# Two fused attentions: turning heads in 32x32 blocks on VectorE instead of with TensorE transposes and ScalarE copies

**Profile.** How to read it: one execution, slowest core, us unless ns; L and a number is a source line. 1 busy time by engine, 2 the same in 40 slices (tenths; PEclk the granted TensorE clock), 3 DMA queues, 4 the chain that set the end, 5 groups by cost and what they waited for, 6 DMA issues and landing times. The chain is left out here.

```text
span 892.0 us, 22133 instructions
## 1 busy us (share of the span) xinstructions
PE 735.9 (83%) x7941; PEld 571.1 (64%) x7941; DVE 606.4 (68%) x1583; ACT 422.3 (47%) x861; POOL 421.5 (47%) x560
## 2 busy tenths in 40 slices
PE   0659899999999999999864898866699888539994
PEld 0235566666667777777653787854467666439993
DVE  3765667777766666677469888867557777647774
ACT  0454555555554444444344566650466666124442
POOL 0336012222226776766820777730555687825551
PEclk9979999999999999999875899996799999659996
DMA  5830000000000000000000111140700000122216
GB/s 170 253 124 1 1 2 1 2 3 1 2 3 1 3 19 14 14 14 14 19 13 3 49 54 55 52 27 0 217 2 2 8 17 20 40 72 74 62 50 189
DMA packets 38222, 37.19 MB, mean 42 GB/s; under 512 B 4851, under 2 KB 30440, under 8 KB 38116
## 3 DMA queue, kind: packets, MB, share of 16 engines
q1 hardware_dynamic: 31204, 24.28, 9.2%
q0 software_dynamic: 4800, 9.40, 4.5%
q10 hardware_dynamic: 2112, 2.10, 0.7%
HBM read 26.76 MB, written 9.46 MB: 41 GB/s over the span
## 5 line engine op out<-in xcount | busy, mean ns | idle before, releaser
L832 DVE TENSOR_REDUCE attend_negmax<-ps 128x4 f32<-128x1024 f32 (+1 forms) x128 | 139.8, 1092 | 91.3 <-PE ps L569 90.8
L755 ACT ACTIVATE attend_prob<-ps 128x1024 f32<-128x1024 f32 (+1 forms) x128 | 110.6, 864 | 160.3 <-PE ps L586 160.0
L569 PE MATMUL ps<-attend_key,attend_query 32*128 32x256 f32 (+2 forms) x1024 | 124.8, 360 | 7.5 <-DVE attend_negmax L832 7.4
L586 PE MATMUL ps<-attend_query,attend_key 32*128 32x256 f32 (+2 forms) x1024 | 127.1, 343 | 0.0
L569 PEld LDWEIGHTS ps<-attend_key,attend_query 32*128 32x128 f32 x1024 | 79.5, 184 | 48.1 <-issue 46.4
L1817 POOL DMA_INDIRECT sums_xs<-table,sums_source x79 | 77.1, 976 | 56.8 <-DVE sums_source L1750 33.0
L578 PE MATMUL ps<-attend_maxT,pick 32*128 32x256 f32 (+2 forms) x512 | 100.2, 387 | 0.5 <-ACT attend_prob L755 0.5
L1535 PE MATMUL ps<-sums_xT,sums_own 128*128 128x128 f32 x632 | 84.2, 280 | 0.0
L1535 PEld LDWEIGHTS ps<-sums_xT,sums_own 128*128 128x128 f32 x632 | 78.5, 195 | 0.0
L586 PEld LDWEIGHTS ps<-attend_query,attend_key 32*128 32x128 f32 x1024 | 77.9, 185 | 0.3
L506 POOL TENSOR_SCALAR attend_rstd<-attend_spread 128x2 f32<-128x2 f32 x32 | 7.4, 231 | 142.5 <-DVE attend_spread L882 142.5
(11 more groups left out here) (356 smaller groups left out, 1764.2 us busy)
## 6 DMA issues: line engine op xcount, KB each, us to landing
w<-in_L_ffn_w SPq DMA_DIRECT2D x1, 4096.0 KB, 27.7
expert_xs<-slots SPq DMA_DIRECT2D x39, 64.5 KB, 1.8
x<-in_x ACTq DMA_DIRECT2D x4, 512.0 KB, 8.0
table<-rows SPq DMA_DIRECT2D x16, 128.0 KB
experts<-in_L_ffn_W SPq DMA_DIRECT2D x1, 2048.0 KB, 8.5
experts<-in_L_ffn_W SPq DMA_DIRECT2D x4, 512.0 KB, 10.3
rows<-outputs SPq DMA_DIRECT2D x8, 256.0 KB, 5.1
out<-expert_result SPq DMA_DIRECT2D x8, 256.0 KB, 2.6
```

The lines of the kernel that those rows point to most:

```text
L569: return nc.tensor.matmul(ps[:, SCORE + i, at:at + width], query[rows, n % 3, a * 128:(a + 1) * 128], key[rows, n % 3, odd, from_:from_ + ...
L586: return nc.tensor.matmul(ps[:, KEY_SCORE + i, at:at + width], key[rows, n % 3, odd, b * 128:(b + 1) * 128], query[rows, n % 3, from_:from ...
L755: nc.scalar.activation(of_pair(t // 4, t % 4)[:, :, 0:wide], ps[:, KEY_SCORE:KEY_SCORE + 2, 0:wide], ACT.Exp).then_inc(prob_ready, 1)
L832: last = nc.vector.tensor_reduce(out=negmax[:, s // 4 % 2, :, r:r + 2, odd].rearrange("p a r -> p r a"), in_=ps[:, SCORE:SCORE + 2, 0:2 * ...
```

**Old kernel.**

| | us |
|---|---|
| median of three runs | 893.64 (893.03 to 894.10) |
| profiled execution | 893.71 |
| its span | 892.0 |
| before the stage `attend` | about 79 |
| scores of `attend`, 128 slots | 79 to 426 |
| drain of `attend` | to about 453 |
| PE / DVE / ACT / POOL busy | 735.9 / 606.4 / 422.3 / 421.5 |

**Computes.**

```python
# full attention, 8 heads of 16, over the 256 tokens of an image
q, k, v = jnp.split(qkv, 3, axis=-1)
attn = jnp.einsum('bihd,bjhd->bijh', q, k) * scale
attn = jax.nn.softmax(attn, axis=2)
out = jnp.einsum('bijh,bjhd->bihd', attn, v).reshape(bs, n, HEADS * D)
out = out @ W_last.T + b_last + xt
...
# window attention, 8 heads of 16, each query sees itself and the 63 tokens before it
attn = jax.nn.softmax(scores, axis=-1)
out = jnp.einsum('bhnqk,bhnkd->bhnqd', attn, v2)
return attn @ Wo.T
```

**Patch.** The bank HEADS is read by VectorE itself with a transpose that turns each 32x32 block in place: column 32k + i on partition 32r + d goes to partition 32r + i, column 32k + d. Since a pair of heads with its sum fits 32 partitions, every token's values and its sum are then on one partition (`headsT`). One reciprocal and one multiplication follow, and a second block transpose gives `normedT` directly. The four and two TensorE transposes and the two ScalarE copies of an image go; the odd keys move from VectorE to ScalarE, right behind the even ones; and the slots of VectorE's work are dealt anew: `take_values` goes from j = 0 to j = 1, the old `normalise` at j = 1 is split into `invert_sums` (j = 1) and `normalise` (j = 2), and the two turns are at j = 0 and j = 3.

```diff
-        heads = sb("heads", [128, 2, 2, 128])
-        recip = sb("recip", [128, 16])
-        normed = sb("normed", [128, 2, 128])
+        headsT = sb("headsT", [128, 2, 8, 32])
+        recip = sb("recip", [128, 2, 8])
+        normed = sb("normed", [128, 8, 32])
...
# TensorE
                     if n >= 1:
                         pe.wait_ge(query_ready, n)
                         pe.wait_ge(odd_ready, n)
+                    if n >= 1:
+                        pe.wait_ge(vaug_ready, n)
...
                         if n >= 1:
-                            pe.wait_ge(heads_ready, n)
+                            pe.wait_ge(heads_turned, n)
...
                 def turn_rows(n):
                     pe.wait_ge(rows_ready, n + 1)
-                    pe.wait_ge(normed_ready, min(2 * n + 6, 2 * COUNT))
+                    if n >= 1:
+                        pe.wait_ge(rowsT_ready, n)
...
                         if runs(n - 4):
                             project_out(n - 4)
-                        if runs(n - 3):
-                            turn_heads(n - 3)
...
                             turn_rows(n - 5)
-                        if runs(n - 3):
-                            turn_normed(n - 3)
...
# ScalarE
+                def take_odd(n):
+                    key_scale = key_scales[:, windowed(n)]
+                    nc.scalar.activation(key[:, n % 3, 1, :], ps[:, PROJECT, N:2 * N], ACT.Identity,
+                                         scale=key_scale[:, 1:2], bias=key_scale[:, 3:4]).then_inc(odd_ready, 1)
...
-                    if j == 0 and runs(n - 3):
-                        take_heads(n - 3)
                     if j == 3 and runs(n + 1):
                         take_query(n + 1)
                         take_even(n + 1)
+                        take_odd(n + 1)
                     if 0 <= s - LAG < SLOTS:
                         exponential(s - LAG)
...
                             take_rows(n - 5)
-                        if runs(n - 3):
-                            take_normed(n - 3)
...
# VectorE
+                def turn_heads(n):
+                    dve.wait_ge(weighted, 2 * n + 2)
+                    if n >= 1:
+                        dve.wait_ge(normed_ready, n)
+                    nc.vector.transpose(headsT[:].rearrange("p g k d -> p (g k d)"), ps[:, HEADS, :])\
+                        .then_inc(heads_turned, 1)
+
+                def invert_sums(n):
+                    dve.wait_ge(heads_turned, n + 1)
+                    nc.vector.reciprocal(recip[:], headsT[:, :, :, 16]).then_inc(recip_ready, 1)
+
                 def normalise(n):
...
+                    nc.vector.tensor_tensor(normed[:].rearrange("p k (g d) -> p g k d", g=2), headsT[:, :, :, 0:16],
+                                            recip[:, :, :, None].to_broadcast([128, 2, 8, 16]), ALU.mult)\
+                        .then_inc(normed_ready, 1)
+
+                def turn_normed(n):
+                    dve.wait_ge(normed_ready, n + 1)
+                    if n >= 1:
+                        dve.wait_ge(out_projected, n)
+                    nc.vector.transpose(normedT[:].rearrange("p a n -> p (a n)"),
+                                        normed[:].rearrange("p k c -> p (k c)")).then_inc(normedT_ready, 1)
...
                     if j == 0:
+                        if runs(n - 3):
+                            turn_heads(n - 3)
+                        if runs(n - 4):
+                            add_out(n - 4)
+                    if j == 1:
                         if runs(n):
                             take_values(n)
+                        if runs(n - 3):
+                            invert_sums(n - 3)
+                    if j == 2:
+                        if runs(n - 3):
+                            normalise(n - 3)
                         if runs(n - 4):
-                            add_out(n - 4)
-                    if j == 1 and runs(n - 3):
-                        normalise(n - 3)
-                    if j == 2 and runs(n - 4):
-                        measure_rows(n - 4)
+                            measure_rows(n - 4)
                     if j == 3:
-                        if runs(n + 1):
-                            take_odd(n + 1)
+                        if runs(n - 3):
+                            turn_normed(n - 3)
```

More of the change, by code:

```diff
@@ L427, in attend @@
         weighted = sem("weighted")
-        heads_ready = sem("heads_ready")
         heads_turned = sem("heads_turned")
@@ L642, in weigh @@
                     mm.then_inc(weighted, 1)
[L644 to L660, removed]
                 def project_out(n):
@@ L784, in _ @@
                 take_even(0)
+                take_odd(0)
                 for s in range(4 * (COUNT + 7)):
                     n, j = s // 4, s % 4
-                    if j == 0 and runs(n - 3):
-                        take_heads(n - 3)
                     if j == 3 and runs(n + 1):
@@ L798, in _ @@
                             take_rows(n - 5)
-                        if runs(n - 3):
-                            take_normed(n - 3)
             @block.vector
             def _(dve):
-                def take_odd(n):
-                    dve.wait_ge(even_ready, n + 1)
-                    key_scale = key_scales[:, windowed(n)]
-                    nc.vector.tensor_scalar(key[:, n % 3, 1, :], ps[:, PROJECT, N:2 * N], key_scale[:, 1:2],
-                                            key_scale[:, 3:4], ALU.mult, ALU.add).then_inc(odd_ready, 1)
                 def take_values(n):
@@ L849, in split_max @@
                         .then_inc(parts_ready, 1)
+                def turn_heads(n):
[7 more added lines that the diff above has]
+                    nc.vector.reciprocal(recip[:], headsT[:, :, :, 16]).then_inc(recip_ready, 1)
                 def normalise(n):
-                    dve.wait_ge(heads_turned, n + 1)
-                    turned = ps[:, TURN, :].rearrange("p (g a r d) -> p g a r d", g=2, a=2, r=4)
-                    nc.vector.reciprocal(recip[:], turned[:, :, :, :, 16].rearrange("p g a r -> p (g a r)"))\
-                        .then_inc(recip_ready, 1)
                     dve.wait_ge(recip_ready, n + 1)
                     if n >= 1:
-                        dve.wait_ge(normed_turned, n)
-                    for a in range(2):
-                        nc.vector.tensor_tensor(
-                            normed[:, a].rearrange("p (r g d) -> p g r d", g=2, d=D), turned[:, :, a, :, 0:16],
-                            recip[:].rearrange("p (g a r) -> p g a r", g=2, a=2)[:, :, a, :, None]
-                            .to_broadcast([128, 2, 4, 16]), ALU.mult).then_inc(normed_ready, 1)
+                        dve.wait_ge(normedT_ready, n)
+                    nc.vector.tensor_tensor(normed[:].rearrange("p k (g d) -> p g k d", g=2), headsT[:, :, :, 0:16],
[7 more added lines that the diff above has]
+                                        normed[:].rearrange("p k c -> p (k c)")).then_inc(normedT_ready, 1)
                 def add_out(n):
@@ L901, in choose @@
                             choose_step(nc, dve, i, tiles, logits, *choice, consts["index"][:, 0:E2], choice_stepped)
-                take_odd(0)
                 for s in range(4 * (COUNT + 7)):
```

15 lines of the change are left out of this document (removed).

**Predicted.** TensorE was taken to bound slots j = 0 and 2, a chain through VectorE's maximum the others. Full images 5.5, window images 10.6 and drain 1.0 sum to 17.1 us off 893.64: 876.5 us, range 871.5 to 886.5.

**After the run.** Change in run time: -1.7%.

The changed kernel takes 878.29 us (median of 4 runs, 877.28 to 878.91); the kernel before, timed beside it on the same chip, takes 893.66 (893.03 to 894.10). The ratio is 0.9827, 95% interval 0.9810 to 0.9844: 15.4 us or 1.7% faster. The prediction said 876.5, with a range of 871.5 to 886.5. The profiled execution took 877.82 us with a span of 876.0, 15.9 and 16.0 less than before.

A forecast was written before the change was run, and what follows sets the result against it.

The forecast's parts named there:

- What bounds the stage: Full images: TensorE binds slots j = 0 and 2, a scores-maximum chain j = 1 and 3, with a 2.55 us floor.
- Spacing for price: Each removed TensorE transpose at j = 0 and 2 saves 0.11 us; 0.66 per window image, 10.6 us over 16.
- The maxima's copy comes due: Full images: ScalarE's copy of the maxima comes 0.2 us late for the next scores by key; gain 0.43 us, not 0.66.
- The turns by the plain rate: VectorE, j = 0 and j = 3: 1.06 ns an element plus 0.14 fixed; heads 0.68 us, normed rows 0.41.
- The room of 1.23 us: VectorE at j = 0: the heads' turn may last about 1.23 us before it delays the next maximum.
- The odd keys at nothing: ScalarE at j = 3: the odd keys' 0.56 us fits 0.87 us of idle time before the exponential, costing nothing.
- a cover of 0.3: ScalarE's spare idle time before the exponential of j = 3, 0.3 us; if gone, at most 0.3 us an image.
- The rival: Window images, j = 3: GpSimd holds up the normed rows' turn, costing 8 us, time 885; chance 0.13.
- the trace agrees with it for L848: VectorE's two-input SBUF subtraction: 0.49 us beside GpSimd's L496, 0.18 in full images, fitting the rule of a shared port.
- The drain: After the last slot: the last image's chain on VectorE alone takes 3.6 us for 4.6, a gain of 1.0 us.
- all of the stage's gain move through to the end: Behind the stage: everything hangs on its last chain and moves up whole, so 17.1 us come off the total.

The follow-up runs named there:

- experiments 1: The changed kernel with six TensorE transposes of the identity put back (four at j = 0, two at j = 2), results unread: 893.11 us, ratio 0.9993.
- 4: The changed kernel with extra turns of the heads on VectorE into a spare tile: two turns 877.38 us, ratio 0.9828; three turns 892.35 us, 0.9996.
- LAG 7: The changed kernel with LAG = 7 for 5, so the scores by key run two slots later: 907.18 us, ratio 1.0165 to the kernel before.
- Experiment 2: The kernel before with only the odd keys moved to ScalarE, behind the even ones: 892.95 us, ratio 0.9992.
- 3: The changed kernel with the odd keys back on VectorE, behind the second turn at j = 3: 880.41 us, ratio 0.9847 to the kernel before.
- LAG 6: The changed kernel with LAG = 6 for 5, so the scores by key run one slot later: 941.77 us, ratio 1.0538 to the kernel before.
- window_spread: The changed kernel with, in window images alone, gate logits moved to j = 1 and turning of rows to j = 3: 879.72 us, ratio 0.9846.

**Why the prediction was right.**

- **What bounds the stage.** TensorE at j = 0 and j = 2, the chain of scores and maximum at the other two: experiments 1 (put back, the images are 11.00 and 10.91 us again) and 4 (VectorE has room for nearly a whole further turn) show it.
- **Spacing for price.** 0.11 us for a transpose, not 0.27: a window image became 0.65 us shorter, 0.66 were foreseen. At 0.27 it would have been 1.6. The window half gave 10.25 us, for 10.6.
- **The maxima's copy comes due.** The mechanism was right, the size taken too large. Image n = 3 gave 10.57 for the new full image, which was 10.49; LAG 7, without that wait, gave the 10.34 that the spacings alone make. So it costs 0.15 us an image and not 0.23: images 5 to 15 gave 0.51 us each for 0.43, images 3 and 4 together 0.65 for 0.8, and the full half 6.23 us for 5.5. Why image n = 3 was a little longer than the new steady image is not shown. The slots were foreseen as 2.6 and 2.8 and are 2.62 and 2.77.
- **The turns by the plain rate.** 0.68 and 0.41 us foreseen, 0.71 and 0.43 measured, from rows of other operations alone. The room of 1.23 us stood the test of experiment 4.
- **The odd keys at nothing.** On ScalarE they take 0.56 us as foreseen, and the exponential behind them (161.54) still has 0.20 us of idle time, for a cover of 0.3. Experiment 2 shows that they gain nothing alone, 3 that left on VectorE they would have cost 2.1 us beside the turns.
- **GpSimd does not hold the turn.** The rival fell with the turn's rows: 0.43 us at 359.19, beside L494 for its first 0.05 us and beside L498 for its last 0.31, and 0.43 us at 162.94, inside L511. In the drain one turn (413.50) lies wholly inside L494 and takes 0.44. The Trainium skill has in "Advanced Engine Details and Errata", section "VectorE Performance Modes", that GpSimd and VectorE block each other where VectorE uses both its ports; the turn of a 128x256 tile from SBUF to SBUF shows no such wait.
- **A reading of the prediction was wrong here.** It says that L848 takes 0.18 us in full images because GpSimd rests there. GpSimd doesn't rest: in images 5 to 15 L848 lies inside L513 and takes 0.18 us all the same (in image 4, 0.31), and in images 0 to 3, where GpSimd does rest, 0.18 too. Beside the masks (L496, in the kernel after L494) it is held to 0.49 in every window image but the first. So the prediction's "the trace agrees with it for L848" is true beside the masks and not beside L513; why the two differ, no run shows. The new `normalise`, which has two inputs in SBUF as well, meets the masks of j = 2, and there GpSimd's instruction takes longer: L494 takes 0.77 us (355.60) for 0.64. L498 takes 0.79 us (356.43) in three images, beside a step of the choice of experts with two inputs. Nobody waited for either.
- **The drain.** 1.2 us for 1.0; its last chain went from 4.6 to 3.2 us, 3.6 were foreseen. The clock falls at the same place in both (15.5 and 15.9 us behind the last maximum), so the comparison holds. But part of what the old chain cost is TensorE at half clock: in experiment 2, at the upper level, the same chain takes 3.7 us. The prediction had no term for the clock in the drain, and that its 1.0 came out near is in part luck.
- **What was missed.** The stage gave 17.7 us, and 18.1 by the clock of the span with the 0.4 us that its first maximum was early; 17.1 were foreseen. The time fell by 15.9 in the profiled execution and 15.4 in the median. The prediction let all of the stage's gain move through to the end; 2.1 us of it were lost again in stages that the change doesn't touch, 1.1 of them within the linear attention. The other traces speak against the earlier start as the cause. Behind the last logits the code is the same in all thirteen kernels, and it takes 438.2 to 441.3 us in the five whose stage ends 14 to 18 us early, and 438.1 to 441.5 in the other eight. So the 2.1 us are no more than what single executions differ by; what makes them differ is not shown. The gain of the stage was foreseen 0.6 us too small and the way behind it taken as unchanged: that the two misses partly cancel in the total is luck.

**What to carry to other kernels.**

Where an engine is fed without a gap, take the price of an instruction from the spacing to the one after it, and only in the slots that this engine bounds. Before moving work onto a second engine, compute the room in each slot from one start of its bounding instruction to the next; here that gave the threshold to a tenth of a microsecond. And look for the wait that comes due when a slot gets shorter: an early part of the trace, where the pipeline isn't full yet, may already show the shorter slot.

**What the runs showed of the hardware.**

- A turn in 32x32 blocks in fp32 takes 0.71 us for 128x512 from PSUM and 0.43 us for 128x256 from SBUF, the rate of a plain pass, and GpSimd at work beside it changes nothing.
- A small subtraction with two inputs in SBUF (L848) takes 0.18 us alone and inside GpSimd's L513, but 0.49 beside GpSimd's mask L496: which instruction GpSimd runs makes the difference.
- Two streams of 32-row matmuls run side by side on different rows of the array; on the same rows they queue up, at 2.7 us in an image of 10.5 (LAG 6).
- Idle time before a weight load is not always room on TensorE: from a 32-row tile to the full height of the array it is 0.33 us in full images and 0.12 in window images, and 0.12 to 0.17 back in full ones; a full-array transpose put between 32-row matmuls lengthened the slot by 0.68 us.
- The clock fell to the lower level in the drain, 5 to 19 us behind the last maximum in thirteen kernels; 8 us of difference went with 1.4 us of time (`window_spread`), and 3.8 us with 1.2 (experiment 2).
